# Four transformer blocks on eight cores: later clears in block 0's MLP, a reordered start and end of the last block's attention

**Trace summary.** The page is one execution under the profiler, slowest core; times in us unless marked ns, Lnnn a source line. Parts: engine busy times, 40 slices in busy tenths (PEclk is TensorE's granted clock), DMA queues, the critical chain, the costliest instruction groups (busy, mean ns, idle before and its releaser), DMA issues. The chain is left out here.

```text
span 371.1 us, 7380 instructions; the slowest of 8 cores (369.3 to 371.1 us)
## 1 busy us (share of the span) xinstructions
PE 346.3 (93%) x2718; PEld 280.4 (76%) x2718; DVE 255.8 (69%) x625; ACT 214.0 (58%) x449; POOL 155.1 (42%) x243
## 2 busy tenths in 40 slices
PE   8999899899999999999997999999999988898986
PEld 8588768898877766598986777666698976565776
DVE  3562576857988865368588988874368559899542
ACT  4553434532667658665463766758745338989162
POOL 3399662300018605815120049108451157993020
PEclk9999999999999999999999999999999998999999
DMA  7999349934334210000057134000000187000000
GB/s 187 294 291 321 143 104 212 208 82 111 85 100 144 88 59 0 2 0 3 3 144 189 37 117 167 34 0 4 2 5 2 34 223 233 25 0 2 3 0 30
DMA packets 15176, 34.20 MB, mean 92 GB/s; under 512 B 2250, under 2 KB 11531, under 8 KB 13084
## 3 DMA queue, kind: packets, MB, share of 16 engines
q1 hardware_dynamic: 14628, 33.26, 31.8%
q10 hardware_dynamic: 512, 0.46, 0.4%
HBM read 25.91 MB, written 0.28 MB: 71 GB/s over the span
## 5 line engine op out<-in xcount | busy, mean ns | idle before, releaser
L1354 ACT ACTIVATE probsT<-ps 128x512 f32<-128x512 f32 x128 | 73.8, 600 | 36.4 <-PE ps L979 32.9
L592 POOL TENSOR_TENSOR rstd<-veps,neg_half 128x2 f32<-128x2 f32 x15 | 10.5, 702 | 113.0 <-DVE veps L1593 103.4
L979 PE MATMUL ps<-q_ring,k_ring 128*128 128x256 f32 x256 | 54.9, 298 | 2.1 <-ACT probsT L1354 1.8
L979 PEld LDWEIGHTS ps<-q_ring,k_ring 128*128 128x128 f32 x256 | 41.8, 189 | 13.2 <-ACT probsT L1354 6.9
L1736 DVE TENSOR_REDUCE neg_max<-ps 128x1 f32<-128x512 f32 x64 | 41.5, 684 | 10.8 <-PE ps L926 10.3
L622 POOL TENSOR_TENSOR w_lo<-w,w_hi 128x256 fp32r<-128x256 f32 x64 | 47.4, 774 | 0.0
L1414 ACT ACTIVATE hid_hi<-ps,vec 128x256 fp32r<-128x256 f32 x56 | 26.6, 475 | 32.4 <-PE ps L1162 31.9
L1726 DVE TENSOR_REDUCE neg_part<-ps 128x2 f32<-128x512 f32 x64 | 40.0, 682 | 4.4 <-PE ps L917 4.4
L1878 DVE TENSOR_TENSOR hid_lo<-ps,hid_hi 128x256 fp32r<-128x256 f32 x56 | 23.1, 421 | 22.4 <-ACT ps L1415 22.2
L992 PE MATMUL ps<-probsT,v_aug 128*32 128x256 f32 x512 | 34.3, 385 | 0.0
L1162 PE MATMUL ps<-h_hi,w_hi 128*128 128x256 f32 x112 | 31.5, 303 | 0.6 <-DVE hid_lo L1878 0.6
(11 more groups left out here) (175 smaller groups left out, 816.4 us busy)
## 6 DMA issues: line engine op xcount, KB each, us to landing
w<-in_w SPq DMA_DIRECT2D x8, 1024.0 KB, 6.6
q_ring<-stage SPq DMA_DIRECT2D x29, 128.0 KB, 2.4
ada_rest<-in_ada_w SPq DMA_DIRECT2D x1, 3584.0 KB, 28.8
k_ring<-stage SPq DMA_DIRECT2D x22, 128.0 KB, 2.4
q_ring<-zeros_ones SPq DMA_DIRECT2D x5, 512.0 KB, 9.0
k_ring<-zeros_ones SPq DMA_DIRECT2D x5, 512.0 KB, 19.3
w_qkv<-in_wqkv SPq DMA_DIRECT2D x3, 768.0 KB, 5.3
rows<-in_rows SPq DMA_DIRECT2D x1, 1152.0 KB, 15.6
```

What stands on the lines that cost most here:

```text
L979: last = mm(ps[:, TS[u % 2], NC * j:NC * (j + 1)], k_ring[:, k_head(l, i), P * kt:P * (kt + 1)], q_ring[:, c, i, :], start=True, stop=True)
L1354: A(probsT[:, prob_tile(u), :], ps[:, TS[u % 2], :], ACT.Exp).then_inc(S["exp_done"], 1)
```

**Starting point.**

- time, median of 3: 371.97 us (371.69 to 373.44)
- profiled execution: time; span of its slowest core: 372.88 us; 371.1 us
- spans of the 8 cores: 369.3 to 371.1 us
- granted TensorE clock, 8 cores: 0.991 to 1.0 of full
- PE busy (warm products among it): 346.3 us, 93%
- DVE busy: 255.8 us, 69%
- ACT busy: 214.0 us, 58%
- POOL busy: 155.1 us, 42%

**Task.**

```python
h = layer_norm(x, ln1_g, ln1_b) * (1.0 + scale) + shift
q, k, v = split(h @ Wqkv)                     # 16 heads of 16
scores = einsum('bhqd,bhkd->bhqk', q, k) / sqrt(16)
scores = scores - torus_dist * torus_scale    # a distance per query and key, a factor per head
scores = where(pad, -1e30, scores)
attn = nan_to_num(softmax(scores))
x = x + einsum('bhqk,bhkd->bqhd', attn, v) @ Wout
x = x + (gelu(layer_norm(x, ln2_g, ln2_b) @ W1 + b1) @ W2 + b2)
```

**Change tried.** Four edits. In block 0's second MLP chunk the clears of neg_max and rec_x move from hidden tile 0 to tiles 5 and 6. In the last block the second k chunk is projected one tile after the other and its third copy is issued by ScalarE right after each tile's rounding, and the queue of SyncE loads that chunk's tile 0 ahead of the first chunk's tile 1. At the end of the last attention the third group's reciprocals are spread, and the first projection is made, behind the loop and behind the last values. For the last group ScalarE copies the spread reciprocals from PSUM to va, and VectorE multiplies them by the output, read from PSUM. Two runs of warm products get shorter.

```diff
-WARM_END = 7
-WARM_LAST = 5
+WARM_END = 2
+WARM_LAST = 2
...
-SPREAD3_AT = {22: 0, 30: 1, 34: 2}
+SPREAD3_AT = {22: 0, 30: 1}
 NORM3_AT = {23: 0, 31: 1, U3 + LAG3T: 2, U3 + LAG3T + 1: 3}
-PROJ3_AT = U3 + LAG3T
...
                 load_q(l, 0, 0, (0, 2) if l == 1 else (0, 1, 2))
-                if l > 1:
+                if l == 2:
                     load_k(l, 0, 1)
                 load_k(l, 1, 0)
+                if l == LAST:
+                    load_k(l, 0, 1)
                 if l > 1:
                     load_k(l, 1, 1)
...
-                if l and not c:
+                if l == LAST or l and not c:
 
                     for i in range(tiles):
                         for t in range(DT):
...
                         spread_reciprocals(LAST, SPREAD3_AT[s])
-                    if s == PROJ3_AT:
-                        proj_part(LAST, 0)
+                spread_reciprocals(LAST, DEN_TURNED)
                 spread_reciprocals(LAST, G - 1)
                 for k in range(NT):
                     values3(G - 1, k)
+                proj_part(LAST, 0)
                 keep_warm(TS[0], WARM_END)
                 proj_part(LAST, PAIRS - 1)
...
                     for t in range(DT):
                         round_half(l, c, 2, "k", 1.0, t)
-                if c and l in (1, LAST):
-                    for t in range(1 if l == 1 else DT):
-                        load_k_again(l, c, t)
+                        if c and l == LAST:
+                            load_k_again(l, c, t)
+                if c and l == 1:
+                    load_k_again(l, c, 0)
 
             def load_k_again(l, c, t):
 
-                act.wait_ge(S["k_rounded"], parts(l, c))
+                act.wait_ge(S["k_rounded"], parts(l, c) if l == 1 else part(l, c, t))
...
                     u -= LAG3E + 1 + LAG3V
-                    if u >= 0 and u % GU == GU - 1:
+                    if u >= 0 and u % GU == GU - 1 and u < U3 - 1:
                         take_out(LAST, u // GU)
+                act.wait_ge(S["spread_ready"], group(LAST, G - 1))
+                A(va[:, 0, G - 1, :], ps[:, spread_bank(LAST, G - 1), 0:NC], ACT.Identity).then_inc(S["out_taken"], 1)
...
                     low, at = low32[:, gg % 2, :], 5 * (g // 2) + 2 * (g % 2)
+                    if g == G - 1:
+
+                        dve.wait_ge(S["values_done"], NT * (group(LAST, 0) - 1) + G)
+                        r = ps[:, OB, 0:NC]
                     TT(o, o, r, ALU.mult).then_inc(S["guard_ready"], 1)
...
                     if c == 1:
-                        if l == 0 and f == 0:
-
-                            dve.wait_ge(S["gates_ready"], 1)
-                            V.memset(neg_max[:], 0.0).then_inc(S["max_cleared"], 1)
-                            V.memset(rec_x[:], 0.0).then_inc(S["rec_cleared"], 1)
                         if f == 1:
                             norm_scale(l + 1, 0, 0)
                         if f == NORM_AT:
                             norm_mod(l + 1, 0, 0)
+                        if l == 0 and f == FT - 3:
+
+                            dve.wait_ge(S["gates_ready"], 1)
+                            V.memset(neg_max[:], 0.0).then_inc(S["max_cleared"], 1)
+                        if l == 0 and f == FT - 2:
+                            V.memset(rec_x[:], 0.0).then_inc(S["rec_cleared"], 1)
```

**Outcome.** Run time stayed within half a per cent, down by 0.34%.

The kernel takes 371.57 us (median of 14 runs) against 372.62 us of 14 runs of the kernel before, the three shown earlier among them. The ratio is 0.9966, with an interval of 0.9954 to 0.9977: about 1.3 us faster (the two medians lie 1.05 us apart), where 2.7 us were forecast. In the profiled execution the spans of the cores are 367.8 to 368.8 us, against 369.3 to 371.1 us.

The account below looks back on a forecast made before the run. TensorE was taken to be waiting at all three changed places. Terms of 1.0, 1.1 and 0.65 us sum to 2.75 of 371.97 us, so 369.2 us; predicted 369.3 us, range 368.4 to 370.7.

Parts of the forecast that it names:

- The clears: Block 0's second MLP chunk: with two clears three hidden tiles later, z starts right behind the root; gain 1.0 us, kept.
- The end: End of the last attention: reciprocals' transposes moved 0.25 us, ScalarE's copy replaced 0.4 us; gain 0.65 us.
- The start: Start of the last attention: second k chunk's tile 0 low part lands at 302.9, releasing the first scores; gain 1.1 us.
- The way that the forecast named for no gain: k's loads stay bound by landing and ScalarE, block 1 takes back block 0's microsecond; only the end's part left, 371.3 us.

**Why the forecast of 2.7 us came out at 1.3.**

The forecast was the sum of three terms: 1.0 us by clears that no longer stand ahead of the next block's norm, 1.1 us by an earlier start of the last attention, 0.65 us at its end. Two were right, and the middle one is not there. The main cause of the measured gain is the clears, with 1.0 us (with them alone moved, the kernel took 0.9968 of before and the median core's span fell by 1.05 us), and then the end of the attention (0.52 us of that span when changed alone). With the start changed alone that span was 0.08 us longer than before, which is within its error.

**The clears: right.** TensorE's wait for z fell from 1.18 to 0.21 us, and all later work of blocks 0 to 2 starts about 1.0 us earlier in the median core. With the clears moved and nothing else the kernel took 0.9968 of before. No wait behind it took the microsecond back.

**The end: right in mechanism, and near in size.** The forecast was 0.65 us: 0.25 by moving the spreading of reciprocals behind the last transposes, 0.4 by taking ScalarE's copy from between the values and VectorE. Measured between the last maximum and the residual on cores with like spacing of the last maxima it is 0.58 us (10.71 to 10.12-10.13 us with the end changed alone): the last values start 0.26 us earlier, and VectorE follows them sooner by 0.32. The forecast put the moved transposes at 0.2 us, where their row has 0.38 us for two that overlap; the last transposes start 0.22 us earlier. In the whole change the medians show 0.81 us, since on half of the cores the last two maxima come late and that delay is made up here.

**The start: the step that failed** is the term "Gain 1.1 us" at the start of the last attention. The forecast said that the first scores wait for the landing of one load, the low part of the second k chunk's first tile, and that they would come 1.1 us earlier with it. The wait was read rightly: on all eight cores the first scores start 0.1 us behind that landing, before and after, and after the change that landing comes 10.9 us behind block 2's last residual on core 0, the core that the forecast was read from, where the forecast had 10.8 us. What failed is that this was priced at 1.1 us and carried to the end. It had two faults.

The first is the size, taken from one core. The profile's slowest core was the latest of the eight in the wait for that load. Counted from block 2's last residual, its first scores started at 12.07 us, while the eight cores ranged from 10.94 to 12.07, with a median of 11.37. After, all lie between 10.77 and 10.95, with a median of 10.86. On core 0 the gain is 1.12 us, just the forecast; in the median it is 0.5 us. On the two earliest cores the load landed at 10.9 us, no later than the warm products ended (11.0), so there was little to gain there.

The second is that the path was ended at the first scores. From the first maximum on VectorE sets the pace: between first and last maximum the median core before takes 34.76 us, of which VectorE is busy 32.78. Between the first two maxima it scales a tile of distances. That took 0.75 us in the median core before, and takes 1.50 us after, since the earlier start puts it under the last of four GpSimd instructions. (The two cores whose scores came first in the kernel before already had 1.08 and 1.10 us there.) These instructions run 0.3 us later than before, counted from the same residual (9.11 against 8.79 us); with both tiles summed together again they start at 8.79 us, so summing tile by tile delays them. That TensorE waits there for h's low parts is argued from the order of its products and one wait of 0.18 us.

With only the start changed the first maximum came 0.40 us earlier and the last 0.15 us later. With GpSimd held back during that scaling it took 0.75 us again, the second maximum came 0.81 us earlier, and the median core's span fell by another 0.46 us. With the scaling moved into VectorE's wait for the first scores the kernel took 370.32 us, 0.9928 of before.

The loss sits at that one place: the stretch from first to last maximum grew from 34.76 to 35.50 us, +0.74, of which the first scaling has +0.75, and from the second to the last maximum the median core takes 33.47 us both before and after. Later meetings are not always paid in full: with GpSimd held back, the eight scalings summed to 8.90 us instead of 8.56, and the stretch was still shorter, 35.19 us, as VectorE's idle time in it fell from 2.1 to 1.1 us.

The Trainium skill, page "SBUF — State Buffer", section "Who interferes with whom", says that VectorE and GpSimd share a pair of ports as an exclusive lock, that a tensor_scalar can take it in a two-port mode, and that the loser waits for the whole of the other's instruction. The trace agrees but for 0.2 us: a scaling takes 0.75 us with GpSimd idle, and one begun 1.0 us before the end of a GpSimd instruction (1.55 us) ends 0.55 us behind it, not 0.75.

A smaller part of the miss of the absolute time is the base: the forecast subtracted from 371.97 us of three runs, and all 14 runs of the kernel before have a median of 372.62 us. The way that the forecast named for no gain, late loads and a gain taken back in block 1, did not happen: the loads came earlier and block 0's microsecond stayed.

Open is a remainder outside the cores' spans: the time lies 1.8 us above the slowest core's span before and 2.0 us after, as means over the runs, and nothing here shows why.

**What to carry to other kernels.**

Follow a gain past the wait that it removes to the engine that sets the pace behind it, and ask what now runs under that engine's next instructions: here 0.5 us of earlier scores were paid with 0.75 us of a longer VectorE instruction. Look at the same wait on all cores before pricing it: on the slowest core it was the longest of the eight. Average the spans of the median core over all runs, too: that resolved effects of 0.5 us that the slowest core's time left open. Work that a pacing engine does between its first two units is cheaper in its wait ahead of the first one, even where it takes longer there.

**What the runs showed of the hardware.**

A VectorE scaling of 128x1024 floats takes 0.75 us with GpSimd idle. When it starts during a GpSimd instruction, its own row grows and no idle time is shown. The eight kernels' profiles hold 512 such scalings; 402 of them had a GpSimd instruction end under them at least 0.2 us behind their start. These took 0.75 to 1.65 us, and every one ended 0.54 to 0.56 us behind that instruction (303.90 and 304.45 on core 3 after; 305.05 and 305.60 with the start changed alone). None of the other 110 took more than 0.75 us. It works the other way too: a GpSimd scaling of 128x512 takes 1.03 to 1.05 us, and 1.48 to 1.57 us in 66 of the 76 cases in which it started during a VectorE scaling; in the other ten VectorE's scaling was the one held up. Removing one such meeting moved others: with GpSimd delayed, the eight scalings summed to 8.90 us, more than with the meeting left in.

In the kernel before, the stretch from first to last maximum less the scalings' sum is nearly the same on a core with a granted clock of 1.00 in that stretch (core 6: 33.94 - 6.99 = 26.95 us) and on one with 0.95 (core 3: 34.76 - 7.84 = 26.92 us). Over all cores this remainder ranges from 26.5 to 27.0 us before and from 26.7 to 27.4 us after, and what sets it isn't shown.

The same 128 KB transfer on the same queue landed after 2.8 us on one core and 3.5 us on another of the same execution.
